# Order of gathers on GpSimd: two of group 3's ahead of the adds, group 4's one per add in tiles 1 and 2

## The chip, the cores and the metric

One Trainium2 chip, 8 cores. The batch of 512 rows is split over the cores, 64 rows on each; weights and tables are repeated, and no core waits for another. The metric is the device time in microseconds of the slowest core, as a median of runs.

## The reference, cut to what matters

39 embedding tables give each batch row a 39 x 16 block `e`. Three layers of a compressed interaction network follow, then a small tower:

```
x0 = e                                  # (b, 39, 16)
xk = e
for W in (f0, f1, f2):
    z   = einsum('bfd,bgd->bfgd', x0, xk)      # all pairs of rows
    cur = einsum('bpd,pm->bmd', z, W)          # to 128 rows
    outs.append(cur); xk = cur
z = sum(concat(outs, 1), -1)                   # (b, 384)
h = relu([z, dense_ctx] @ W_top1 + b_top1)
h = relu(h @ W_top2 + b_top2)
y = h @ W_top3
```

All of it is float32.

## The kernel before, in words

A core has 64 batch rows and 16 columns to each, 1024 columns. They are cut into 8 tiles of 128 columns (8 batch rows), and the tiles into five groups, 0 to 4, of 1, 1, 1, 2 and 3 tiles (`GROUP_TILES`, L28). The text before the code calls group 3 the fourth group and group 4 the last.

**Gathers.** The embedding rows come by indirect DMA, issued by GpSimd (L357): 3, 3, 3, 6 and 8 gathers for the groups, 23 in all, each of 120 rows of 64 bytes. From the seventh on, gather i first waits until gather i-2 has landed (L356, `FREE`, `FLIGHT`). GpSimd issues the first `EARLY` of them right away. The rest stand between its adds: `LATE[tile][a-1]` gathers behind add number a of that tile (L381 to L383). GpSimd's work is in program order, so an add behind a gather waits for what the gather waits for.

**Groups 3 and 4 take a way through DRAM.** When all gathers of a group have landed, SP writes the gathered rows to DRAM in two layouts (`write_x`, L304: `x_other`, then `x_one`), and reads them back (`read_x`): the first half of `other_side` (L319), `one_side` (L327), the second half of `other_side` (L319). Behind group 4's reads SP issues the loads for the tower (`tops`, L339 on). The groups 0 to 2 are spread by TensorE instead.

**Layer 1 of group g+1** is done while the tiles of group g run through layer 2. Its steps stand at slots, where slot s is bank s of the group's tiles, ten banks to a tile. At `TURN_SLOTS[g]` TensorE transposes `one_side` (`turn`, L664), for which it waits on that group's read from DRAM. One slot later ScalarE copies the transposes to `xs` (L410) and `one_side` to PSUM (L416), behind its own multiplication of that bank if it has one. At `PRODUCT_SLOTS[g]` VectorE makes the seven products `zp` (L516), at `L1_SLOTS[g]` TensorE multiplies them with the weights (L675), and at `C_SLOTS[g]` ScalarE and VectorE write the result as `c_hi` and `c_lo` (L420, L521). Only then can the group's own tiles start.

**Layer 2 of a tile.** For each of ten banks of up to four features TensorE makes three products into one of four PSUM buffers (L699, L700, L703). Banks of kind A are scaled by ScalarE into `scaled` (L431) and then added up by GpSimd (L379), the sum folded in half into `part` (L388). Banks of kind D are scaled and added by VectorE (L544, L548). A bank can start when the bank four before it has been read. In the middle of the next tile VectorE adds both sums (`add_halves`, L562, at bank 5), makes `cur2` (`finish`, L589, at bank 7), and TensorE makes the Gram product that layer 3 needs (L717, behind bank 9). VectorE's instructions are in program order too: what is queued behind `add_halves` waits with it for GpSimd.

**The load of `w2`** (2,496 KB, L473) is issued by ScalarE when it has done its banks of tile 3. Then come tiles 5 to 7, and at the end the products of layer 3 (L804) and the tower.

Of the kernel before, what the change touches and what calls it, by code (L numbers as in the profile page):

```python
# [50 lines left out]
NGATHER = sum(GATHERS)  # L51
FREE = GATHERS[0] + GATHERS[1]
FLIGHT = 2
EARLY = 9
LATE = ((2, 1, 1, 1, 1), (2, 2, 2, 2))
assert EARLY + sum(map(sum, LATE)) == NGATHER


# [19 lines left out]


PRODUCT_SLOTS = ((3, 3, 4, 4, 5, 5, 6), (3, 3, 4, 4, 5, 5, 6), (4, 4, 4, 5, 5, 6, 6),  # L80
                 (10, 11, 12, 13, 14, 15, 16))
L1_SLOTS = ((5, 5, 6, 7, 7, 8, 8), (5, 5, 6, 7, 7, 8, 8), (5, 5, 6, 7, 7, 8, 8),
            (12, 13, 14, 15, 16, 17, 17))
C_SLOTS = (8, 8, 8, 18)
TURN_SLOTS = (8, 8, 2, 8)

Z1_SLOT = 1
HALVES = (6,) + (5,) * (TILES - 2)
# [32 lines left out]
def build(nc, table, rows, pairs, f1, f2, top, top_row, top_last, dense, constants, out):  # L121
    with ExitStack() as ctx:
# [228 lines left out]
        def _(pool):  # L351
            def gather(first, n):
                for i in range(first, first + n):
                    if i >= FREE:

                        pool.wait_ge(landed[i - FLIGHT], 16)  # L356
                    nc.gpsimd.indirect_dma_start(  # L357
                        xg[:, i * D:(i + 1) * D], None, table,
                        bass.IndirectOffsetOnAxis(ap=index[:, i:i + 1], axis=0)).then_inc(landed[i], 16)
# [4 lines left out]
            pool.wait_ge(index_done, 1)  # L364
            gather(0, EARLY)
            gathers = EARLY

            for tile in range(TILES):
# [4 lines left out]
                for a in range(1, n):  # L373
# [6 lines left out]
                                            ALU.add).then_inc(add_done, 1)  # L380
                    if tile < len(LATE):  # L381
                        gather(gathers, LATE[tile][a - 1])
                        gathers += LATE[tile][a - 1]  # L383
                pool.wait_ge(add_done, done + n - 1)
# [8 lines left out]
        def _(act):  # L393
# [12 lines left out]
            def turn_out(g):  # L406

                act.wait_ge(turned, g + 1)
                t = GROUP_TILES[g]
                nc.scalar.copy(xs[:, FIRST_TILE[g]:FIRST_TILE[g] + t, 0:NF],  # L410
                               t_ps[:, 0:t * NF].rearrange("p (t f) -> p t f", f=NF)).then_inc(turned_out, 1)
# [23 lines left out]
            def gram_read(tile):  # L435

                act.wait_ge(gram_ready, tile + 1)
                parts = ((0, NF + 1),) if tile < TILES - 1 else ((0, GRAM_SPLIT), (GRAM_SPLIT, NF + 1))
                for lo, hi in parts:
                    nc.scalar.copy(gs[:, lo:hi, tile * BT:(tile + 1) * BT], gram_of(tile)[:, lo:hi, :]  # L440
                                   ).then_inc(gram_out, 1)
# [11 lines left out]
            for tile in range(TILES):  # L453
# [3 lines left out]
                for j in range(NBANK):  # L457
# [5 lines left out]
                    if tile >= 2 and j == GRAM_READ:  # L463
                        gram_read(tile - 2)
                    if g + 1 < NG and s == TURN_SLOTS[g] + 1:
                        turn_out(g + 1)
# [184 lines left out]
        def _(pe):  # L651
            def turn(g):

                if g >= DIRECT:
                    pe.wait_ge(one_in[g], 16)

                wait(pe, turned_out, g)
                if 0 < g < DIRECT:
                    pe.wait_ge(multiplied, (g + 1) * ZB)
                if g > DIRECT:  # L660

                    pe.wait_ge(multiplied, g * ZB)
                for t in range(GROUP_TILES[g]):
                    last = nc.tensor.transpose(t_ps[:, t * NF:(t + 1) * NF],  # L664
                                               one_side[0:NF, g % 2, t * P:(t + 1) * P], ident)
                last.then_inc(turned, 1)
# [98 lines left out]
            for tile in range(TILES):  # L765
# [3 lines left out]
                for j in range(NBANK):  # L769
# [8 lines left out]
                    if g + 1 < NG:  # L778
                        if s == TURN_SLOTS[g]:
                            turn(g + 1)  # L780
# [131 lines left out]
```

## Time and profile before

| | us |
|---|---|
| median of 3 runs | 128.53 (128.36 to 128.57) |
| the profiled execution | 127.28 |
| its span on the slowest core, core 1 | 125.7 |
| TensorE busy | 107.7 (86%) |
| VectorE busy | 76.3 (61%) |
| GpSimd busy | 72.2 (57%) |
| ScalarE busy | 59.8 (48%) |

The span runs from the first to the last instruction of one core. Busy shares are averages over stages that have different limits. "PE" is TensorE, "PEld" its weight loads, "DVE" VectorE, "ACT" ScalarE, "POOL" GpSimd, "SP" SyncE; a q behind a name is the engine's sequencer or queue. The granted TensorE clock is a share of 2.4 GHz, so 0.50 is 1.2 GHz. Line numbers (L357) are those of the kernel.

### The profile page before, as it was taken

The numbers are of one execution on the slowest core, as the hardware profiler recorded it, in microseconds if no ns is written. First come the engines' busy times: TensorE is split into PE (matmuls) and PEld (weight loads), VectorE is DVE, ScalarE is ACT, GpSimd is POOL, SyncE is SP. The second block draws the span as 40 slices with busy tenths as digits, with TensorE's granted clock in tenths as the row PEclk, the third lists the DMA queues.
The fourth block names the chain that finished last, engine by engine and source line by source line (L and its number), as shares of the span: only waits on it lengthen the run. The fifth ranks groups of instructions, "written<-read, shape, count | busy, mean of one in ns | idle before, by whom it ended". The sixth has DMA issues, their size and how long they took to land.

```text
span 125.7 us, 2545 instructions; the slowest of 8 cores (123.0 to 125.7 us)
## 1 busy us (share of the span) xinstructions
PE 107.7 (86%) x566; PEld 87.9 (70%) x566; DVE 76.3 (61%) x237; ACT 59.8 (48%) x203; POOL 72.2 (57%) x68
## 2 busy tenths in 40 slices
PE   5943797999999770999399999999999999889893
PEld 5932696888887530777278687678868687569791
DVE  0003636995856880260994999958997999930001
ACT  0006234995755461133048775448859859510110
POOL 0287204299899882898982885445695985800000
PEclk9999559999999998559959999999999999999975
DMA  0972793000000338200326999950000000000000
GB/s 16 228 259 39 231 299 128 6 5 5 2 2 8 74 41 250 59 5 2 74 64 141 269 301 393 380 223 4 0 3 0 5 3 0 3 0 5 0 0 0
DMA packets 6111, 11.09 MB, mean 88 GB/s; under 512 B 2147, under 2 KB 5195, under 8 KB 5713
## 3 DMA queue, kind: packets, MB, share of 16 engines
q1 hardware_dynamic: 4943, 7.07, 20.2%
q10 hardware_dynamic: 418, 3.68, 8.2%
q0 software_dynamic: 736, 0.18, 1.9%
q8 instruction: 5, 0.08, 0.3%
q14 instruction: 9, 0.07, 0.2%
HBM read 10.18 MB, written 0.74 MB: 87 GB/s over the span
## 4 chain that ended last, share of the span: by engine, by line
PE 55%; DMA 17%; issue 11%; DVE 7%; POOL 6%; ACT 1%; DVEq 1%; SPq 0%; ACTq 0%; POOLq 0%
PE y_ps L699 11%; PE y_ps L703 10%; PE y_ps L700 10%; DMA xg<-table,index 8%; PE c_ps L675 8%; DVE part L548 5%; POOL xg L357 5%; DMA one_side<-x_one 4%; PE y_ps L804 4%; PE m_ps L717 3%; DMA rows_sb<-rows 3%; DMA x_one<-xg 3%; PE t_ps L724 2%; PE y_ps L724 2%; PE m_ps L752 1%
## 5 line engine op out<-in xcount | busy, mean ns | idle before, releaser
L431 ACT ACTIVATE scaled<-y_ps,xs 128x128 f32<-128x128 f32 x164 | 46.7, 374 | 22.5 <-PE y_ps L703 18.1
L548 DVE SCALAR_TENSOR_TENSOR part<-y_ps,xs,part 128x128 f32<-128x128 f32 x132 | 37.5, 341 | 9.2 <-PE y_ps L703 8.5
L699 PE MATMUL y_ps<-w_hi,c_hi 128*128 128x512 f32 x80 | 38.1, 477 | 0.9 <-DVE part L548 0.9
L379 POOL TENSOR_TENSOR pool_sum<-pool_sum,scaled 128x512 f32<-128x512 f32 x24 | 31.1, 1297 | 7.3 <-ACT scaled L431 5.2
L357 POOL DMA_INDIRECT xg<-table,index x23 | 23.9, 1041 | 17.4 <-DMA xg<-table,index 13.0
L703 PE MATMUL y_ps<-w_hi,c_lo 128*128 128x512 f32 x80 | 32.1, 401 | 0.0
L700 PE MATMUL y_ps<-w_lo,c_hi 128*128 128x512 f32 x80 | 32.0, 400 | 0.0
L699 PEld LDWEIGHTS y_ps<-w_hi,c_hi 128*128 128x128 f32 x80 | 15.9, 199 | 5.9 <-issue 2.3
L675 PE MATMUL c_ps<-zp,ws 117*128 117x128 f32 (+2 forms) x70 | 17.9, 371 | 2.0 <-DVE zp L516 2.0
L703 PEld LDWEIGHTS y_ps<-w_hi,c_lo 128*128 128x128 f32 x80 | 15.7, 197 | 3.7 <-issue 0.4
L700 PEld LDWEIGHTS y_ps<-w_lo,c_hi 128*128 128x128 f32 x80 | 15.8, 198 | 3.4 <-issue 0.2
L675 PEld LDWEIGHTS c_ps<-zp,ws 117*128 117x128 f32 x70 | 13.0, 217 | 4.4 <-issue 2.4
L379 POOL TENSOR_TENSOR pool_sum<-scaled 128x512 f32<-128x512 f32 x8 | 10.8, 1348 | 7.4 <-ACT scaled L431 7.0
L562 DVE TENSOR_TENSOR half<-part 128x256 f32<-128x256 f32 x7 | 6.1, 878 | 6.0 <-POOL part L388 6.0
L399 ACT CAST w_hi<-w 128x512 fp32r<-128x512 f32 (+1 forms) x10 | 5.5, 608 | 4.4 <-DMA w<-f 4.4
L732 PE MATMUL y_ps<-scaled 128*128 128x128 f32 x38 | 6.2, 342 | 1.5 <-DVE scaled L593 1.5
L732 PEld LDWEIGHTS y_ps<-scaled 128*128 128x128 f32 x38 | 6.1, 256 | 1.4 <-issue 1.4
L600 DVE TENSOR_TENSOR ws<-orders 117x896 f32<-117x896 f32 x1 | 1.1, 1093 | 9.8 <-DMA orders<-pairs 9.8
L717 PE MATMUL m_ps<-xd,cur 128*128 128x320 f32 x16 | 6.3, 475 | 0.9 <-DVE cur L589 0.9
L496 DVE TENSOR_TENSOR w_lo<-w,w_hi 128x512 fp32r<-128x512 f32 (+1 forms) x10 | 6.4, 673 | 0.9 <-ACT w_hi L399 0.9
L544 DVE TENSOR_SCALAR part<-y_ps,xs 128x128 f32<-128x128 f32 x16 | 4.8, 344 | 3.0 <-PE y_ps L703 3.0
L388 POOL TENSOR_TENSOR part<-pool_sum 128x256 f32<-128x256 f32 x8 | 5.9, 739 | 1.3 <-POOL pool_sum L379 1.2
(70 smaller groups left out, 90.4 us busy)
## 6 DMA issues: line engine op xcount, KB each, us to landing
w<-f ACTq DMA_DIRECT2D x1, 2496.0 KB, 12.6
tops<-top SPq DMA_DIRECT2D x1, 1280.0 KB
w<-f SPq DMA_DIRECT2D x1, 1216.0 KB, 9.4
orders<-pairs ACTq DMA_DIRECT2D x1, 819.0 KB
w<-f SPq DMA_DIRECT2D x1, 768.0 KB, 6.4
other_side<-x_other SPq DMA_DIRECT2D x1, 702.0 KB
other_side<-x_other SPq DMA_DIRECT2D x1, 526.5 KB
w<-f SPq DMA_DIRECT2D x1, 512.0 KB, 8.9
```

What stands on the lines that cost most here:

```text
L357: nc.gpsimd.indirect_dma_start(xg[:, i * D:(i + 1) * D], None, table, bass.IndirectOffsetOnAxis(ap=index[:, i:i + 1], axis=0)).then_inc(la ...
L379: nc.gpsimd.tensor_tensor(pool_sum[:, a % 2, :], before, scaled[:, u, a, :], ALU.add).then_inc(add_done, 1)
L431: nc.scalar.activation(scaled[:, tile % 2, a, i * M:(i + 1) * M], y_ps[:, (tile * NBANK + j) % YB, i * M:(i + 1) * M], ACT.Copy, scale=xs[ ...
L496: nc.vector.tensor_tensor(w1_lo[:, w], w1[:, w], w1_hi[:, w].bitcast(F32), ALU.subtract).then_inc(w1_low, 1)
L548: nc.vector.scalar_tensor_tensor(out=to, in0=y, scalar=x, in1=to, op0=ALU.mult, op1=ALU.add).then_inc(stt_done, 1)
L562: nc.vector.tensor_tensor(half[:, u, :, :], part[:, u, 0:2, :], part[:, u, 2:4, :], ALU.add).then_inc(half_done, 1)
L675: nc.tensor.matmul(c_ps[:, 0:cols(g)], ws[:, k, :], zp[:, i % ZRING, 0:cols(g)], start=(k == 0), stop=(k == ZB - 1)).then_inc(l1_step, 1)
L699: nc.tensor.matmul(to, hi, w1_hi[:, w], start=True, stop=False)
L700: nc.tensor.matmul(to, hi, w1_lo[:, w], start=False, stop=False)
L703: nc.tensor.matmul(to, lo, w1_hi[:, w], start=False, stop=True).then_inc(y_ready, 1)
L717: nc.tensor.matmul(to, cur2[:, u, :], x, start=(tile < TILES - 1), stop=True).then_inc(gram_ready, 1)
L732: nc.tensor.matmul(y_ps[:, i % YB, 0:P], scaled[:, 0, 0, 0:P], scaled[:, 0, 0, 0:P], start=True, stop=True)
```

## The change

Two more gathers, both of group 3, are issued ahead of GpSimd's first add. The other four of group 3 stand one behind each of the first four adds of tile 0, and none behind the fifth. The eight of group 4, which stood two behind each add of tile 1, now stand one behind each add of tiles 1 and 2. No gather, add or wait is added or taken away.

The transposes of group 3 (`TURN_SLOTS[2]`) go from slot 2 to slot 3, with their copies one slot later too; its products stay. The transposes of group 4 go from slot 8 (in tile 3) to slot 10 (the first bank of tile 4), its products from slots 10 to 16 to slots 12 to 16, and its layer-1 steps from 12 to 17 to 13 to 17. `C_SLOTS` stays at 18.

```diff
-EARLY = 9
-LATE = ((2, 1, 1, 1, 1), (2, 2, 2, 2))
+EARLY = 11
+LATE = ((1, 1, 1, 1, 0), (1, 1, 1, 1), (1, 1, 1, 1))
 assert EARLY + sum(map(sum, LATE)) == NGATHER
...
 PRODUCT_SLOTS = ((3, 3, 4, 4, 5, 5, 6), (3, 3, 4, 4, 5, 5, 6), (4, 4, 4, 5, 5, 6, 6),
-                 (10, 11, 12, 13, 14, 15, 16))
+                 (12, 12, 13, 14, 14, 15, 16))
 L1_SLOTS = ((5, 5, 6, 7, 7, 8, 8), (5, 5, 6, 7, 7, 8, 8), (5, 5, 6, 7, 7, 8, 8),
-            (12, 13, 14, 15, 16, 17, 17))
+            (13, 13, 14, 15, 15, 16, 17))
 C_SLOTS = (8, 8, 8, 18)
-TURN_SLOTS = (8, 8, 2, 8)
+TURN_SLOTS = (8, 8, 3, 10)
```

## Rows read from the trace of the kernel before

**Rows 1.** The profile's page: the span, and those of the cores.

```profile
span 125.7 us, 2545 instructions; the slowest of 8 cores (123.0 to 125.7 us)
```

**Rows 2.** Core 1's chain that ended last: start us, us, what.

```profile
12.23 7.97 DMA xg<-table,index
...
39.47 2.29 DMA xg<-table,index
...
45.45 4.75 DMA one_side<-x_one
...
58.14 0.98 POOL xg L357
```

**Rows 3.** Core 1, GpSimd in order of time: start us, us, what [idle before it].

```profile
24.85 1.82 POOL L357 DMA_INDIRECT xg<-table,index  x1 [2.40 <-DMA xg<-table,index]
...
44.33 1.20 POOL L357 DMA_INDIRECT xg<-table,index  x1 [0.27 <-issue]
...
50.67 0.98 POOL L357 DMA_INDIRECT xg<-table,index  x1 [2.66 <-DMA xg<-table,index]
51.69 1.28 POOL L379 TENSOR_TENSOR pool_sum<-pool_sum,scaled 128x512 f32<-128x512 f32 x1
53.15 0.99 POOL L357 DMA_INDIRECT xg<-table,index  x1 [0.18 <-DMA xg<-table,index]
...
59.15 0.76 POOL L388 TENSOR_TENSOR part<-pool_sum 128x256 f32<-128x256 f32 x1
```

**Rows 4.** Core 1, TensorE: transposes, second stall, starts of tile 3, slot 11, tile 5.

```profile
50.44 0.41 PE L664 MATMUL t_ps<-consts,one_side 39*128 39x39 f32 x2 [4.17 <-DMA one_side<-x_one]
...
61.95 1.10 PE L675 MATMUL c_ps<-zp,ws 117*128 117x256 f32 x4 [1.95 <-DVE zp L516]
...
64.19 1.09 PE L699 MATMUL y_ps<-w_hi,c_hi 128*128 128x512 f32 x1
...
74.29 0.40 PE L699 MATMUL y_ps<-w_hi,c_hi 128*128 128x512 f32 x1
...
85.20 0.64 PE L699 MATMUL y_ps<-w_hi,c_hi 128*128 128x512 f32 x1
```

**Rows 5.** Core 1, ScalarE: the load of `w2`.

```profile
72.80 0.36 ACTq L473 DMA_DIRECT2D w<-f  x1
```

**Rows 6.** Core 1 by stretch: length, busy us by engine, granted clock, DMA share, GB/s.

```profile
50.00:56.25 6.25, 5.81 (x16) 4.62 (x16) 2.78 (x9) 1.65 (x6) 5.07 (x5) 0.50 0.17 43
...
76.00:80.00 4.00, 4.00 (x16) 2.83 (x15) 3.91 (x12) 2.34 (x9) 1.31 (x2) 1.00 1.08 408
...
85.61:93.28 7.67, 7.44 (x33) 5.89 (x33) 6.92 (x23) 6.24 (x23) 5.80 (x5) 1.00 0.00 1
```

**Rows 7.** Core 1, SP's queue: group 3's write, group 4's write and first read.

```profile
41.83 0.36 SPq L304 DMA_DIRECT2D x_other<-xg  x1
...
60.76 0.32 SPq L304 DMA_DIRECT2D x_other<-xg  x1
...
63.74 0.30 SPq L319 DMA_DIRECT2D other_side<-x_other  x1
```

**Rows 8.** Core 2: group 4's write and its transposes.

```profile
60.11 0.32 SPq L304 DMA_DIRECT2D x_other<-xg  x1
...
70.00 0.38 PE L664 MATMUL t_ps<-consts,one_side 39*128 39x39 f32 x3
```

**Rows 9.** DMA issues of core 1, between 60 and 75 us: engine, count, size.

```profile
other_side<-x_other SPq DMA_DIRECT2D x1, 702.0 KB
...
one_side<-x_one SPq DMA_DIRECT2D x1, 175.5 KB
```

**Rows 10.** Core 3: its first add, transposes of group 3, the clock behind them.

```profile
25.72 1.64 POOL L379 TENSOR_TENSOR pool_sum<-scaled 128x512 f32<-128x512 f32 x1 [2.55 <-ACT scaled L431]
...
48.91 0.28 PE L664 MATMUL t_ps<-consts,one_side 39*128 39x39 f32 x2 [3.21 <-DMA one_side<-x_one]
...
52.00:53.00 1.00, 1.00 (x5) 0.82 (x4) 1.00 (x4) 0.74 (x3) 0.73 (x2) 0.72 0.00 0
```

## The prediction

> **What bounds the kernel now.** I read the spans of the cores first [rows 1]: 123.0 to 125.7 us, core 1 the slowest, so the argument goes by core 1. Its profiled execution took 127.28 us, 1.6 us outside the span; the median of the runs, 128.53 us, is 1.25 us above that execution, and I carry the difference in time over to the median.
>
> Then the chain of waits [rows 2]. It runs through TensorE's matrix products, except in the middle, where it leaves TensorE twice. At 39.47 it is the last gather of the fourth group (group 3 when counted from zero, as below), then the write of that group to DRAM, then the read back, up to 50.20; TensorE stands at the transposes `turn(3)` for 4.17 us [rows 4]. At 58.14 it is GpSimd: a gather and the last add of tile 1, `part`. VectorE waits for that add with its half sum, the products queued behind it wait too, and TensorE idles 1.95 us more [rows 4]. From 85.20 (tile 5) on nothing of the gathers is left: a tile takes 7.67 us, with TensorE busy for 7.44 and VectorE for 6.92 of them [rows 6]. So the end moves by what the start of tile 5 moves by, and tile 5 starts when group 4's layer 1 is done, which starts with `turn(4)`.
>
> GpSimd's order of time [rows 3] says who feeds both stalls. In tile 1 it carries eight gathers and four adds, and the second wait inside them is 2.66 us for a landing that was issued while group 3's transfers ran.
>
> **Step 1: group 3's gathers.** No instruction is added or removed; 23 gathers and all adds stay. Steady price of a gather and its following add: 0.18 gap, 0.99 gather, 0.02 gap, 1.30 add = 2.49 us [rows 3]. On core 1 the ninth gather ends at 26.67. Two more behind it, with gaps of 0.27: 29.17. The landing that the second of them needs is at 24.85 + 2.7 = 27.6, in time. Adds one to five with four gathers between: 1.30 + 4 x 2.49, to 40.4; the last gather of group 3 starts at 30.47 + 3 x 2.49 + 0.18 = 38.1, instead of 39.47. Gain 1.3 us; `part` of tile 0 comes 0.2 us later, and TensorE's later wait covers that. Group 3's write goes at 40.5 and its read is there at 40.5 + 8.37 (41.83 to 50.20 before) = 48.9. `turn(3)` now stands one bank later, at 47.0, and stalls 1.9 us instead of 4.17. ScalarE copies the transposes out behind the multiplications of bank 4, which TensorE makes only after `turn(3)`, so the operands are out at about 51.7, against 51.44 before: this step alone gives next to nothing.
>
> **Step 2: tile 1.** Four gathers instead of eight. From 41.4: first add to 43.0; gather and add twice to 48.0; the third gather needs the landing of one issued at 43.2, just ahead of the reads; with about 6 us, as such gathers took before (issued at 44.33, landed at 50.65 [rows 3]), that is about 49.0. Then gather, add, gather, `part`: it ends at 53.5 instead of 59.91, 6.4 us earlier. The second stall goes, and tile 3 starts at about 58.5 instead of 64.19: 48.9 plus the 13.75 us from `turn(3)` to there before (50.44 to 64.19 [rows 4]), less 1.95 of idle time, 1.3 of the bank that now stands ahead, and some 0.9 of slow clock.
>
> **Step 3: tile 2, where the price is paid.** Its adds now carry four gathers of group 4. First add from 53.6 to 55.2, then gather and add three times, 3 x 2.49, to 62.7, then the last gather at 62.9, and `part` ends at 64.7. The last gather before was at 58.14. So the last group's last gather is 4.75 us later, because `part` of tile 1 and four adds now stand ahead of it (0.9 + 1.5 + 3 x 1.3 and their gaps), less some 1.5 us of stall. Everything that TensorE gains in steps 1 and 2 is ahead of `turn(4)`, and waits there.
>
> **Step 4: from that gather to tile 5.** SP's write of group 4 follows 2.62 us behind the gather's start (58.14 to 60.76 [rows 2, 7]): 65.5. Behind the write's issue the read back lands 8.4 us later at the least (group 3 on this core, a smaller group) and 9.9 at the most (core 2 ran `turn(4)` at 70.00 without waiting, with the write issued at 60.11 [rows 8]). I take 9.2: 74.7. Before, group 4's transfers had the DMA engines nearly to themselves; the 2,496 KB load of `w2` was issued at 72.80, behind tile 3's multiplications [rows 5]. Tile 3 now ends earlier, so that load goes at some 66 (58.5 and the 8.6 us from 64.19 to 72.80, less 1.2 of slow clock in them), just ahead of the reads, which are issued 2.98 us behind the write (60.76 to 63.74 [rows 7]), at 68.5. Its bounds: nothing, or the whole load first, 2,496 KB at 408 GB/s [rows 6] = 6.1 us. I take an equal share, the 702 KB of the first half and the 175.5 KB of `one_side` that must land [rows 9] at 408 GB/s, 2.2 us, which is nearer to nothing than to all, since a gather issued at 12.23 beside the loads of `w1` landed after 7.97 us instead of 2.29 but did land before they ended [rows 2]. `turn(4)`: 76.9.
>
> The Trainium skill (DMA: Bandwidth & Descriptors, "Issuing engines are not separate DMA queues") says that transfers started by different engines run on the same 16 DMA engines and interleave. By that rule the load takes a share of the reads' time, and what the sum gives stays; were transfers served in their order of issue, whatever queue they are on, the reads would wait for all of the load and it would be 3.9 us more, the harsher form below. The late landing beside `w1` agrees with the rule.
>
> TensorE has banks up to slot 10 done at about 68.0 (`part` at 64.7, half sum 0.43, VectorE's bank 1.1, then TensorE's bank 9, Gram and bank 10), and then idles 9 us. What is left after `turn(4)` is slots 11 to 19, seven layer-1 products and a Gram product: 74.29 to 85.20 before, 10.9 us, and 0.4 for the transposes [rows 4]. VectorE has five banks (1.1 each) and seven products (0.5 each) in it, 9 to 10 us, so it hides. That makes 88.2. After the 4.17 us stall the granted clock was 0.50 (1.2 GHz instead of 2.4) until 56.25, 5.8 us after TensorE went on [rows 6]; on core 3 it went on at 48.91 and had 0.72 between 52 and 53, so the clock was back at 52.6, 3.7 us [rows 10]. Half of that is lost: 1.8 to 2.9, I take 2.4. Tile 5 starts at 90.6, instead of 85.20: 5.4 us later.
>
> **Other cores.** On core 3 the ninth gather had ended when GpSimd stood idle for 2.55 us ahead of its first add [rows 10]. There the two added gathers fit in but for their last 0.3 us, where on core 1 they put the first add off by 2.5. All that follows is 2.2 us less late, and tile 5 3.2 us later. The slowest core sets the time, and which core has the late landing, and whether one has it, can change from run to run; between 5.4 and 3.2 I take 4.4 us: 128.5 + 4.4 = 132.9 us.
>
> **The rivals.** A milder form: the reads of group 4 don't feel `w2`. The 2.2 us go: 4.4 less 2.2, 130.7 us. For it: the write is out before the load starts, and no row shows a read of this kind beside a load. Against it: the landing beside `w1` [rows 2].
> A harsher form: `w2` is served first, as at the far end of the bound: 6.1 instead of 2.2 us: 136.8.
> The other side, faster: gathers that no longer stall. With fewer gathers in tile 1 no landing is waited for (1.0 us less), the chain of transfers takes the 8.4 us of group 3, `w2` costs nothing, and TensorE's idle time leaves the clock whole: 61.9 + 2.6 + 8.4 = 72.9, with 11.3 us to tile 5: 84.2, 1.0 us sooner, and 2.2 more on a core like core 3: between them 1.6, 126.9. It decides when `turn(4)` runs before 73.9 on core 1, which is 85.20 less 11.3. For it: step 2 does take away stalls worth 4 to 6 us on TensorE, and a core like core 3 is near that point. Against it: the adds that stand ahead of the last gather are there whatever the DMA does, and 4.2 us of idle time was enough to lose the clock.
> No change is where these meet. That the change doesn't do what it says isn't likely: the order on GpSimd is the program's.
>
> **How the numbers follow.** My forecast 0.60, the mild form 0.15, the harsh one 0.07, all slower: 0.82. The faster one 0.12, no change 0.06; 0.2% (0.26 us) is about what can be told from no change here. The range takes in the mild form and no change and the clock's and `w2`'s bounds: 128.3 to 136.5; left out are the faster case and the harsh one, 0.19. The forecast's own range is 130.5 to 135.5.
>
> **What would show it.** Right: GpSimd's last gather starts 2.5 to 5 us later; `part` of tile 1 about 6 us earlier; TensorE's idle time ahead of `turn(3)` falls to 0 to 2 us and a new one of 5 to 10 us stands ahead of the transposes of group 4, with the read of `x_one` as its releaser; the granted clock is 0.50 for some us behind it; `w2` is issued before the reads of group 4; tile 5 starts 2 to 5.5 us later, and the last 40 us are as before. Wrong: `turn(4)` doesn't wait, or waits to less than 74 us, or the last gather is less than 2 us later.

## The result and the profile after

| | us |
|---|---|
| before, median of 4 runs | 128.44 (128.31 to 128.57) |
| changed, median of 4 runs | 138.63 (138.37 to 138.79) |
| ratio | 1.0794, 95% interval 1.0761 to 1.0827 |
| spans of the profiled execution, by core | 133.2 to 136.9 (before 123.0 to 125.7) |

The change makes the kernel 10.2 us slower; 4.4 were forecast, with a range that ended at 136.5. The sign was right and the size was not. In some executions a die of the chip runs slower, whatever the kernel; the times and ratios below leave those out, so that for some kernels only one or two runs are left.

The chain that ended last, on core 0, the slowest (start us, us, what):

```profile
61.89 3.76 DMA xg<-table,index
...
66.09 11.21 DMA x_one<-xg
77.37 4.92 DMA one_side<-x_one
82.29 0.35 issue
82.64 0.51 PE t_ps L664 x3
```

The last gather is at 61.89, where [rows 2] had 58.14. Behind it stands one DMA of 11.21 us, `x_one`, the second half of group 4's write to DRAM; `x_other` (240 KB) and `x_one` (175.5 KB) are 415 KB together. TensorE, in the same stretch (start us, us, what, idle time before it and what ended it), stood at `turn(4)`:

```profile
48.43 0.28 PE L664 MATMUL t_ps<-consts,one_side 39*128 39x39 f32 x2 [1.25 <-DMA one_side<-x_one]
...
82.64 0.51 PE L664 MATMUL t_ps<-consts,one_side 39*128 39x39 f32 x3 [14.97 <-DMA one_side<-x_one]
```

Those answer to [rows 4]: the stall at `turn(3)` went from 4.17 us to 1.25, and a new one of 14.97 us stands at `turn(4)`, where there was 0.28. GpSimd, SP's queue and ScalarE's queue show what met:

```profile
61.89 1.00 POOL L357 DMA_INDIRECT xg<-table,index  x1 [0.18 <-POOL pool_sum L379]
...
65.26 0.36 ACTq L473 DMA_DIRECT2D w<-f  x1
...
65.72 0.32 SPq L304 DMA_DIRECT2D x_other<-xg  x1
66.09 0.44 SPq L304 DMA_DIRECT2D x_one<-xg  x1
76.87 0.30 SPq L319 DMA_DIRECT2D other_side<-x_other  x1
77.37 0.31 SPq L327 DMA_DIRECT2D one_side<-x_one  x1
```

The load of `w2` goes 0.46 us ahead of the write, where before it came 12 us behind it [rows 5, 7], and there `turn(4)` did not wait for its data at all. The write's issue to the first read's takes 11.15 us instead of 2.98 [rows 7]. By stretch (length, busy us by engine, granted clock, DMA share, GB/s):

```profile
50.00:71.00 21.00, 14.98 (x65) 11.50 (x63) 14.93 (x45) 11.31 (x41) 18.69 (x17) 1.00 0.25 55
72.00:88.00 16.00, 5.36 (x14) 4.13 (x15) 2.98 (x9) 1.79 (x6) 0.43 (x1) 0.50 0.84 263
```

Up to 71 the clock is full, so the half clock behind `turn(3)` of [rows 6] is gone as well on this core. From 72 to 88 TensorE is busy for 5.36 of 16 us, at 1.2 GHz.

The rows of the DMA queues show how the two met. q10 is ScalarE's queue and carries the load, q1 is SP's and carries the write (window; packets, MB, share of the 16 engines' time):

```profile
q10 hardware_dynamic: 55, 1.10, 95.1%
...
q10 hardware_dynamic: 72, 1.44, 94.8%
q1 hardware_dynamic: 60, 0.03, 2.5%
...
q1 hardware_dynamic: 799, 0.39, 65.8%
```

The first line is 67 to 71 us: no packet of the write, though it was issued at 65.72. The next two are 71 to 75 us: about as many packets of the write as of the load, but a packet of the load is 20 KB (1.44 MB in 72) and one of the write 0.5 KB. The last is 75 to 77 us, when the load is through: all the rest of the write goes at once. Why its first packet comes so late isn't shown.

The whole difference in the start of tile 5, core 0 after (96.74) against core 1 before (85.20), adds up from the same points:

| stretch | before | after | difference |
|---|---|---|---|
| last gather issued | 58.14 | 61.89 | 3.75 |
| from there to the write's issue | 2.62 | 3.83 | 1.2 |
| write's issue to `turn(4)` | 11.40 | 16.92 | 5.5 |
| `turn(4)` to tile 5 | 13.04 | 14.10 | 1.1 |
| sum | | | 11.5 |

On not every core is it the write that is held up. On core 2 the write took 3.66 us, and the reads behind it were late:

```profile
62.95 0.32 SPq L304 DMA_DIRECT2D x_other<-xg  x1
...
66.61 0.30 SPq L319 DMA_DIRECT2D other_side<-x_other  x1
67.38 1.12 SPq L327 DMA_DIRECT2D one_side<-x_one  x1
...
69.06 5.22 SPq L339 DMA_DIRECT2D tops<-top  x1
```

with `turn(4)` at 81.57. There too the queues pass packets and not bytes alike: from 71 to 75 us 56 packets and 1.12 MB of the load, 33 packets and 0.05 MB of the reads. Write and reads together take nearly the same on all eight cores, 15.3 to 18.6 us. That number, from the write's issue to `turn(4)`, is taken for the kernels below from their eight cores.

### The profile page after: what moved, and what is told of

The parts are those of the page before. It is cut to its first block, busy times and chain, and to the rows that moved or that the text cites. A ratio compares the mean times of both kernels' runs of the same rounds, so it can differ in the third digit from the quotient of the medians.

```text
span 136.9 us, 2545 instructions; the slowest of 8 cores (133.2 to 136.9 us)
## 1 busy us (share of the span) xinstructions
PE 107.8 (79%) x566; PEld 87.0 (64%) x566; DVE 78.1 (57%) x237; ACT 59.9 (44%) x203; POOL 72.7 (53%) x68
## 4 chain that ended last, share of the span: by engine, by line
PE 49%; DMA 23%; issue 10%; POOL 6%; DVE 5%; ACT 4%; SPq 1%; DVEq 0%; ACTq 0%; POOLq 0%
PE c_ps L675 9%; DMA x_one<-xg 8%; PE y_ps L699 8%; PE y_ps L703 7%; PE y_ps L700 7%; DMA w<-f 7%; DMA xg<-table,index 5%; DVE part L548 4%; DMA one_side<-x_one 4%; PE y_ps L804 3%; POOL pool_sum L379 3%; PE y_ps L752 3%; ACT scaled L431 2%; POOL xg L357 2%; PE m_ps L717 2%
## 5 line engine op out<-in xcount | busy, mean ns | idle before, releaser
L699 PE MATMUL y_ps<-w_hi,c_hi 128*128 128x512 f32 x80 | 37.3, 466 | 2.1 <-DVE part L548 2.1
L357 POOL DMA_INDIRECT xg<-table,index x23 | 24.4, 1060 | 14.8 <-DMA xg<-table,index 9.3
L699 PEld LDWEIGHTS y_ps<-w_hi,c_hi 128*128 128x128 f32 x80 | 15.4, 193 | 8.3 <-issue 4.9
L703 PEld LDWEIGHTS y_ps<-w_hi,c_lo 128*128 128x128 f32 x80 | 15.4, 193 | 3.6 <-issue 0.4
L664 PE MATMUL t_ps<-consts,one_side 39*128 39x39 f32 x8 | 1.6, 272 | 16.2 <-DMA one_side<-x_one 16.2
L664 PEld LDWEIGHTS t_ps<-consts,one_side 39*128 39x128 f32 x8 | 1.0, 168 | 18.0 <-issue 18.0
L732 PE MATMUL y_ps<-scaled 128*128 128x128 f32 x38 | 7.0, 372 | 1.5 <-DVE scaled L593 1.5
L732 PEld LDWEIGHTS y_ps<-scaled 128*128 128x128 f32 x38 | 6.9, 285 | 1.4 <-issue 1.4
L516 DVE TENSOR_TENSOR zp<-t_ps,other_side 117x256 f32<-117x256 f32 (+1 forms) x14 | 6.0, 480 | 3.0 <-ACT t_ps L416 3.0
L410 ACT COPY xs<-t_ps 128x39 f32<-128x39 f32 (+2 forms) x5 | 1.1, 225 | 13.9 <-PE t_ps L664 13.9
## 6 DMA issues: line engine op xcount, KB each, us to landing
other_side<-x_other SPq DMA_DIRECT2D x1, 526.5 KB
```

The source lines that it names most:

```text
L357: nc.gpsimd.indirect_dma_start(xg[:, i * D:(i + 1) * D], None, table, bass.IndirectOffsetOnAxis(ap=index[:, i:i + 1], axis=0)).then_inc(la ...
L516: nc.vector.tensor_tensor(zp[:, i % ZRING, 0:cols(g)], one, other, ALU.mult).then_inc(multiplied, 1)
L699: nc.tensor.matmul(to, hi, w1_hi[:, w], start=True, stop=False)
L703: nc.tensor.matmul(to, lo, w1_hi[:, w], start=False, stop=True).then_inc(y_ready, 1)
L732: nc.tensor.matmul(y_ps[:, i % YB, 0:P], scaled[:, 0, 0, 0:P], scaled[:, 0, 0, 0:P], start=True, stop=True)
```

## The experiments

**Take the load away from group 4's transfers.** The whole change, with

```diff
-W2_TILE = 3
+W2_TILE = 4
```

> The changed kernel with the load of w2 issued behind tile 4 instead of tile 3. Theory W (the load of w2, now ahead of group 4's write, holds that write up: its write took 11 us instead of 3): the write takes 3 us again, TensorE's idle time ahead of group 4's transposes falls from 15 to about 7 us, and the time is about 130.5 (129.5 to 131.5), so still slower than before by 2 because the last gather is later. Theory R (the write is slow for another reason, such as its place or the core's own gathers): the write still takes about 11 us and the time stays at 138 to 139.

Two runs took 131.02 and 132.28 us, before on the same chip 127.78. Write to `turn(4)` has a median of 9.5 us (8.3 to 11.5) instead of 17.7. Core 0:

```profile
62.35 0.32 SPq L304 DMA_DIRECT2D x_other<-xg  x1
...
72.23 0.51 PE L664 MATMUL t_ps<-consts,one_side 39*128 39x39 f32 x3 [6.48 <-DMA one_side<-x_one]
...
85.67 0.36 ACTq L473 DMA_DIRECT2D w<-f  x1
```

The load cost 8.2 us in this stretch, and some 6 to 7 of the 10.2 us of the time; R falls. The rest, 3.2 to 4.5 us, is above the 2 that were expected.

**Half the load.** The whole change, with half of `w2`'s columns loaded and the other half left out:

```diff
-                    act.dma_start(w2[:], f2).then_inc(w2_in, 16)
+                    act.dma_start(w2[:, 0:NF * M // 2], f2[:, 0:NF * M // 2]).then_inc(w2_in, 16)
```

> The changed kernel with only the first half of w2's columns loaded (the other half keeps w1's values, so the last products are of other data). Theory W: the write of group 4 waits for 1.2 MB instead of 2.5, lands 4 us sooner (7 us instead of 11), and the time is about 134.5. Theory R: 138 to 139.

Two runs took 132.71 and 133.72 us, 134.5 was expected. Write to `turn(4)` has a median of 13.9 us (13.7 to 15.4). Core 3:

```profile
62.81 0.32 SPq L304 DMA_DIRECT2D x_other<-xg  x1
...
64.84 0.36 ACTq L473 DMA_DIRECT2D w<-f  x1
...
76.62 0.51 PE L664 MATMUL t_ps<-consts,one_side 39*128 39x39 f32 x3 [10.43 <-DMA one_side<-x_one]
```

No load, half and all of it: 9.5, 13.9, 17.7. The median start of tile 5 goes the same way: 86.4, 90.3 and 95.4 us. (The time of the slowest core does not follow so evenly: in a_w2_late three cores had their last gather some 3 us later than the others.) The price goes with the bytes, 4.4 us for 1,248 KB and 8.2 for 2,496, some 300 GB/s; in the four us from 71 to 75 above the load moved at 360 GB/s on core 0 and at 280 on core 2. The half load has as many packets as the whole, each half as large, so the price is not one of the number of packets. Group 4's transfers did get turns beside the load, but of packets so much smaller that nearly all of their bytes came behind it.

**The other direction.** The kernel before, with

```diff
-W2_TILE = 3
+W2_TILE = 2
```

> The kernel before with the load of w2 issued behind tile 2 instead of tile 3, at about 64, where group 4's write is nearly done and its reads are issued. Theory W in its strong form (what is queued beside the load lands only when most of it has moved): the reads land near 75 instead of by 72, TensorE idles some 4 us ahead of the transposes of group 4 and the time is 132 to 136. An even share of the engines (the prediction's step 4): reads 2 us later, 129 to 130.5. Theory R: 128.5.

136.02 us, ratio 1.0625 (1.0514 to 1.0735). The old gathers, the old slots, and 8 us lost. The load goes 3 us behind the write here, between the first read (63.12) and that of `x_one` (63.77) (core 1):

```profile
60.12 0.32 SPq L304 DMA_DIRECT2D x_other<-xg  x1
...
63.21 0.36 ACTq L473 DMA_DIRECT2D w<-f  x1
...
79.40 0.51 PE L664 MATMUL t_ps<-consts,one_side 39*128 39x39 f32 x3 [9.17 <-DMA one_side<-x_one]
```

Write to `turn(4)`: 19.3 us on this core, with a median of 15.9 on all eight. So reads suffer as writes do, and the even share of the prediction, 2.2 us, is refuted: it would have given 129 to 130.5, as expected for that case. On three cores `turn(4)` ran at 70.8 to 72.7, and there VectorE stood for the second half of `other_side` instead (4.94 us on core 6), so that tile 5 was late on them too, at 87.9 to 90.3.

**Load behind the write, beside the reads.** The whole change, with

```diff
+                    act.wait_ge(one_written[NG - 1], 16)
                     act.dma_start(w2[:], f2).then_inc(w2_in, 16)
```

> The changed kernel, where ScalarE waits until x_one of group 4 is written before it issues w2; the load is then beside the reads instead of the write. Theory W: the write takes 3 us, the reads share the engines with the load and pay 2 to 6 us, the time is 132.5 to 137. If only writes to DRAM suffer, the reads take their usual 5 us and the time is 130 to 131. Theory R: 138 to 139.

One run took 137.19 us; the profile is of a slower one, of 140.64 us, so its stretches are a weaker proof. On core 0 the load goes at 66.48, in the moment of the read of `x_one`, and `turn(4)` runs at 80.09 (18.0 us behind the write). On three more cores it ran after 14.8 to 17.1 us. On the other four (1, 2, 5 and 6) it ran after 10.7 to 12.3 us, but tile 5 was not sooner there: it starts 28 to 33 us behind the write on all cores, against 21 to 24.5 in a_w2_late. The expected 132.5 to 137 is just exceeded, in one run; it makes little difference whether the load falls on the write or on the reads.

**The two halves of the change apart.** First its gathers alone, then its slots alone:

```diff
-EARLY = 9
-LATE = ((2, 1, 1, 1, 1), (2, 2, 2, 2))
+EARLY = 11
+LATE = ((1, 1, 1, 1, 0), (1, 1, 1, 1), (1, 1, 1, 1))
```

> The gathers of the change with the slots of before. The write of group 4 again meets the load of w2, so its transposes run when the data lands, 15 to 18.5 us behind the write's issue, and two more banks and a Gram product then stand behind them (13.0 us to tile 5 at full clock instead of 11.3): 139.5 to 141, a little slower than the whole change. If the gathers alone cost less than the whole change (the slots a part of the price): below 138.

> The kernel before with the new slots alone; the gathers stand as before. Theory W+G (what costs is the load of w2, met because tile 3 ends early, and the later last gather, not the slots): w2 is issued near 72 behind group 4's reads, write issue to tile 5 stays at 23 to 26 us, the time is that of before within 0.7 us. Rival S (the later slots themselves cost, since the transposes and products start two banks later and the layer-1 steps are packed closer): 1 to 3 us slower than before.

Gathers alone: 132.49 us in one run, not the 139.5 to 141 expected. Slots alone: 126.94 us, ratio 0.9929 (0.9890 to 0.9967), a little faster than before. So some +5 and -0.9 make +10.2 together: neither half is what costs most, their meeting is. The gathers alone, once more:

> d_gathers_only once more, whose profile was of a disturbed run. Load issued 0.7 us behind the transposes of group 4; time 132.5 to 134.5 when undisturbed, 4 to 6 us slower than before from the later last gather (2 to 4 us), two banks more behind the wait (1.7) and the slow clock.

Two runs took 132.76 and 133.15 us, 4.8 and 5.2 above the 127.98 of before. Core 6:

```profile
65.55 0.32 SPq L304 DMA_DIRECT2D x_other<-xg  x1
...
76.86 0.51 PE L664 MATMUL t_ps<-consts,one_side 39*128 39x39 f32 x3 [10.90 <-DMA one_side<-x_one]
...
77.67 0.36 ACTq L473 DMA_DIRECT2D w<-f  x1
```

Here is what the prediction had not seen. With the old slots the load is issued right behind `turn(4)`, 0.8 us on every core, however early tile 3's banks are done. The kernel before shows the same: on core 1 the load went at 72.80 [rows 5], 0.64 us behind these transposes:

```profile
72.16 0.35 PE L664 MATMUL t_ps<-consts,one_side 39*128 39x39 f32 x3 [0.28 <-issue]
```

`TURN_SLOTS[3] = 8` puts `turn_out(4)`, ScalarE's wait for those transposes, and the wait for `one_side` behind it, in bank 9 of tile 3, and the load stands behind both in ScalarE's program. So the load could never overtake the write and the first two reads of group 4. `TURN_SLOTS[3] = 10` puts those waits into tile 4, behind the load. With the slots alone the load does go ahead of `turn(4)` (core 2: 71.39 and 73.38), but 11.7 us behind the write, and `turn(4)` doesn't wait at all: the data was there.

**That order by itself.** The gathers of the change and the slots of before; ScalarE's load of `w2` is moved from behind `turn_out(4)` to ahead of it, both in bank 9 of tile 3:

```diff
+                    if tile == W2_TILE and j == NBANK - 1:
+                        act.wait_ge(w1_high, NBANK)
+                        act.wait_ge(w1_low, NBANK)
+                        act.dma_start(w2[:], f2).then_inc(w2_in, 16)
                     if g + 1 < NG and s == TURN_SLOTS[g] + 1:
                         turn_out(g + 1)
...
-                if tile == W2_TILE:
-
-                    act.wait_ge(w1_high, NBANK)
-                    act.wait_ge(w1_low, NBANK)
-                    act.dma_start(w2[:], f2).then_inc(w2_in, 16)
```

> The gathers of the change with the slots of before, and only one thing moved: ScalarE issues w2 ahead of its wait for group 4's transposes instead of behind it, both in bank 9 of tile 3. Theory O (with the slots of before that wait holds the load back until group 4 has landed; the slots of the change lift it): the load goes at 64 to 66, group 4's transposes run 15 to 18.5 us behind the write's issue instead of 8 to 11, and the time is 139 to 141.5 against some 132.5 to 136 of d_gathers_only. Rival (the slots cost in another way): as d_gathers_only.

140.23 us, ratio 1.0961 (1.0887 to 1.1034). Write to `turn(4)` has a median of 17.7 us, against 9.4 in d_gathers_again. Core 5:

```profile
65.27 0.32 SPq L304 DMA_DIRECT2D x_other<-xg  x1
...
66.25 0.36 ACTq L468 DMA_DIRECT2D w<-f  x1
...
83.03 0.51 PE L663 MATMUL t_ps<-consts,one_side 39*128 39x39 f32 x3 [17.20 <-DMA one_side<-x_one]
```

One load on the other side of ScalarE's waits for group 4, with the gathers and the slots the same, makes 133 into 140.

**The order restored in the whole change.**

```diff
+                    act.wait_ge(other_in[NG - 1][1], 16)
                     act.dma_start(w2[:], f2).then_inc(w2_in, 16)
```

> The whole change, with a wait on ScalarE ahead of w2 until all reads of group 4 have landed. Theory O: the load goes at 72 to 76, write issue to transposes is 8.5 to 11 us, time 131 to 133.5 as a_w2_late. ScalarE's banks of tile 4 stand behind that wait, which costs nothing since TensorE waits there too. Rival: 138 to 139.

Two runs took 132.93 (the profiled one) and 134.41 us. Write to `turn(4)` is 8.2 to 11.2 us again. But "costs nothing" was wrong: `turn_out(4)` and the copy of `one_side` now stand behind the wait, and it lasts until the second half of the reads has landed, 2.8 us behind `turn(4)` on core 0, where VectorE waits 2.18 us for the copy ahead of its first products. `turn(4)` to tile 5 took 15.9 to 19.6 us, against 13 to 14.3 in a_w2_late.

**Group 3 alone, and `w2` late by itself.** f has the change's gathers of tile 0 and leaves group 4's eight in tile 1, with the old slots; h is f with `W2_TILE = 4`; i is the kernel before with `W2_TILE = 4`:

```diff
-EARLY = 9
-LATE = ((2, 1, 1, 1, 1), (2, 2, 2, 2))
+EARLY = 11
+LATE = ((1, 1, 1, 1, 0), (2, 2, 2, 2))
```

> The kernel before with two more gathers of group 3 ahead of the adds, and one per add for the other four; group 4's eight stay two per add in tile 1, and the slots stay. Theory: group 3's write is issued 1 to 3.5 us earlier (38 to 40.5), the stall ahead of its transposes falls from 3.2 to 5.5 us to 1 to 3, but GpSimd's part of tile 1 still ends near 58 because of its eight gathers, so the second stall grows and takes most of it back; last gather 0 to 2 us earlier; time 126.5 to 128 with before at 127.8. If the stall at group 3's transposes were what mattered: 124.5 to 126.

> As f_group3_only, with w2 loaded behind tile 4. If f loses something because its tile 3 ends earlier and w2 meets group 4's reads, this one is 1 to 4 us faster than f; if not, the same within 0.5 us.

> The kernel before with w2 loaded behind tile 4 alone. Theory W: in the kernel before the reads of group 4 have landed when w2 is issued, so nothing is gained: the same within 0.5 us. If even there the load meets the second half of other_side: 0.5 to 2 us faster.

f: 127.16 us in one run, before on the same chip 128.13. In its profile group 3's write goes at 37.7 to 39.2 us, `part` of tile 1 ends at 55.7 to 58.8, and tile 5 starts at 81.0 to 84.6, before at 82.9 to 85.2. h: ratio 0.9950 (0.9905 to 0.9996). i: 128.05 and 128.60 us against 128.13, no difference. So the group 3 part is worth some 0.6 us, 1.2 at the far end of the interval, and the load, where it stood before, cost nothing that two runs show.

**Looking for a version that beats both.** p is the slots alone with `W2_TILE = 4`; k, l and m are the whole change with `W2_TILE = 4` and none, one and two of group 4's gathers put over to tile 2:

```diff
-LATE = ((1, 1, 1, 1, 0), (1, 1, 1, 1), (1, 1, 1, 1))
+LATE = ((1, 1, 1, 1, 0), (2, 2, 2, 2))                 # k
+LATE = ((1, 1, 1, 1, 0), (2, 2, 2, 1), (1, 0, 0, 0))   # l
+LATE = ((1, 1, 1, 1, 0), (2, 2, 1, 1), (1, 1, 0, 0))   # m
```

> The slots of the change alone, with w2 behind tile 4. In e_slots_only w2 was issued at 70 to 71, ahead of the transposes but behind the landing of group 4; if that had cost something this one is faster than e (ratio below 0.990), if not the same as e, 0.993.

> The change with group 4's eight gathers left in tile 1 (two per add) and w2 loaded behind tile 4: group 3 early, the new slots, nothing beside group 4's transfers. Gains of e and f added: 1 to 2 us faster than before, ratio 0.985 to 0.992. If the two gains are the same one (the second stall limits both): as e, 0.993.

> As k, with one of group 4's gathers behind the first add of tile 2 instead of in tile 1: part of tile 1 ends 1.2 us earlier, the last gather comes about 1.3 us later. While the data of group 4 lands before slot 10 is reached (it had 2 to 3 us to spare in e) this gains 0.5 to 1.2 us over k: ratio 0.978 to 0.988. If there is no slack: as k.

> As k, with two of group 4's gathers behind the first two adds of tile 2: part of tile 1 2.5 us earlier, last gather about 3 us later, data of group 4 at 71 to 72, about when slot 10 is reached near 70: a stall of 1 to 2 us, so as l or up to 1 us slower.

p: ratio 0.9933 (0.9896 to 0.9969), the same as e, so e loses nothing to the load. k has two runs, 127.98 and 129.72 us, and l one, 125.58 us, the least of all; that is too few to place them. m: ratio 1.0183 (1.0099 to 1.0268), and in its profile `turn(4)` waits 1.3 to 4.2 us on all cores: two gathers put over are already too many, which is the prediction's step 3 with half its weight. The version shown to beat both kernels, by 0.7%, is e, the slots without the gathers (and p, its twin). Why it gains I can't say from its profile, which is of the slowest of its ten runs (128.21 us): its tile 5 starts at 83.4 to 85.5 us, in the spread of before.

## Why the prediction was wrong

**Steps 1 and 2 held, in part.** The stall at `turn(3)` is 0.3 to 1.3 us on seven cores and gone on one (1.9 forecast on core 1, 0.26 measured, since GpSimd's first add started at 27.14 there and not at 29.2). `part` of tile 1 ends at 50.1 to 53.0 us against 57.6 to 59.9, some 7 us earlier; 53.5 was forecast, 6.4 us earlier. Tile 3 starts at 58.23 on core 0, 58.5 was forecast, and the clock is full there. What these two steps bring is lost at `turn(4)`, as forecast.

**Step 3 held.** The last gather is issued at 60.5 to 62.1 us (median 61.2), before at 55.9 to 58.1 (median 57.5): 3.7 us later, between the 2.55 and 4.75 that the two kinds of core gave. Without the load in the way, in a_w2_late and d_gathers_again, 3 to 5 us of the slowdown are left: the later gather and the half clock behind the stall that it makes, which no run here takes apart.

**Step 4 failed, in the term for the load of `w2`.** It was taken as 2.2 us for an even share, with 6.1 as its far end; it is 8.2 us (17.7 less 9.5). With 8.2 in place of 2.2 the forecast's 4.4 becomes 10.4 us, and 10.2 was measured. The stages around it held: the forecast had the write at 65.5 and 13.7 us from `turn(4)` to tile 5, core 0 shows 65.72 and 14.10. Three choices made the term small. The share was taken in bytes, and the queues alternate in packets, here of 20 KB against 0.5 and 1.5. The rate was read from 76 to 80 us, 408 GB/s [rows 6], which is of two queues together: 1.22 MB on the load's own, 305 GB/s, so even the far end of the bounds, 6.1 us, was too low. And the row that was nearest, the gather of 12.23 that landed after 7.97 us beside the loads of `w1` [rows 2], was read as nearer to nothing because it landed before they ended. They ended 0.7 us later: the last of them was issued at 11.49 and took 9.4 us. So the row showed a price of 5.7 us for a transfer of 7.7 KB, nearly all of the loads. (The 702 KB of [rows 9] are the second half of `other_side`; the first half is 526.5 KB, so the even share would have been 1.7 us and not 2.2.) The Trainium skill's rule, that such transfers interleave on the same engines (DMA: Bandwidth & Descriptors, "Issuing engines are not separate DMA queues"), was taken to mean equal shares of bytes, which gives 2.2 us. The trace agrees that they interleave, 60 packets of one and 72 of the other in the same 4 us, but the runs show a price of the load's own bytes, 8.2 us.

**The cause was put in the wrong edit, too.** The time of the load's issue came out right (66 forecast, 65.26 measured), but its reason was only half of the cause: it was put down to tile 3 ending earlier. With the gathers of the change and the old slots the load is issued at 70.6 to 77.7 us (d_gathers_again); with only its place against the waits exchanged (n) it goes at 61.8 to 66.3, so the early end of tile 3 doesn't let it go by itself. The new slots alone don't bring it forward either: in e tile 3 ends late, and it goes at 69.2 to 71.4. It takes both. The prediction moved `turn(4)` on TensorE and counted what that delays, but not what stood behind ScalarE's wait for it and became free.

**The clock and what is left behind `turn(4)`** came out right in their sum, by two errors that cancel. The clock is 0.50 behind the long stall, until 88.8 us on core 0, and `turn(4)` to tile 5 took 14.10 us there (13.2 to 14.3 on all cores) where 13.7 were forecast. In e, with the same slots, no wait and a full clock, it takes 12.15 us and not the 11.3 of the forecast; so the clock cost 1.0 to 2.2 us and not 2.4.

Of the rivals, the harsh form (the load served first) came nearest, at the reads. It came true in effect, with a higher price, and at the write on four cores (0, 1, 3 and 5), though the write and the reads did get packets in between. The faster case fell in its premise on the clock: without the load beside it (a_w2_late) `turn(4)` ran at 71.9 to 73.5 on five cores, before the 73.9 from which it should decide, but `turn(4)` to tile 5 took 12.9 to 14.3 us there and not 11.3, so tile 5 came at 85.6 to 86.5, no sooner than before.

## What to carry to other kernels

When a wait moves in an engine's program, list what was queued behind it and has no wait of its own: a bulk load can have been in its right place only by that. If a large load must not run beside a short dependent chain of transfers, say so with a wait or a place of its own, rather than by an accident of order. A share of the DMA engines beside a load with large packets is to be counted in packets: look at their sizes on both queues. And price two edits apart as well as together; here their prices didn't add.

## What the runs showed of the hardware

A dependent write (415 KB) and read (702 KB up to what `turn(4)` needs) through DRAM, which take 9.5 us from issue to use alone, took 13.9 us beside a load of 1,248 KB from another queue and 17.7 beside one of 2,496 KB: the price is about the load's own time, whether the load falls on the write or on the reads. While both queues had work, about as many packets passed on each (60 and 72 in 4 us on core 0), of 0.5 KB on one and 20 KB on the other, so that the bytes went nearly all to the load. The issue of a transfer can be held up too: on core 2 that of `tops`, behind the same reads on SP's queue, took 5.22 us beside the load, where it takes 0.49 without it (core 1 of the kernel before).
